# Rounding w2 later on VectorE, and adding b1 with two 32-row matmuls

## What was changed

The rounding of w2 (`quantise_weights(1)`, two VectorE instructions) moves from ahead of `choose(0)` to behind `combine_g(0)`. The six rows of b1 are laid out twice over: the first half of the columns at partitions 0 to 5, the second half at 32 to 37, in a tile of 64 rows by 512; 12 transfers bring them in place of 6. GpSimd writes the parts of 1/scale into both groups of columns of `aug`, which the transposing transfer turns into rows. The two matmuls that add b1 to a tile then take 32 rows each, one at partition 0 and one at partition 32, in place of 128 rows each.

```diff
--- before.py
+++ after.py
@@ -45,6 +45,7 @@
 GR = NB // NG * H
 RE_E, IM_E, RE_O, IM_O = range(4)
 NPART = 6
+Q_ROWS = 32
 FIRST_LATE = NB // NG
 B_SEG = 16
 HQ = 4
@@ -217,11 +218,12 @@
         hid_and_least = [wf[:, k, 0:FF + 1] for k in range(NA)]
         b1_part = sb("b1_part", [NPART * B_SEG, FF // B_SEG], BF16)
         b1_split = sb("b1_split", [NPART * B_SEG, FF // B_SEG], BF16)
-        b1_rows = sb("b1_rows", [P, FF], BF16)
+        b1_rows = sb("b1_rows", [2 * Q_ROWS, FF // 2], BF16)
         parts = sb("parts", [NPART * B_SEG, 2])
         neg_mean = sb("neg_mean", [P, NA])
         xn_bias = sb("xn_bias", [P, NA])
         aug = c_half[:, 0].bitcast(BF16).rearrange("p (a k) -> p a k", a=NA)
+        aug_twice = aug[:, :, 0:2 * Q_ROWS].rearrange("p a (g k) -> p a g k", g=2)
         aug_t = sb("aug_t", [P, NB, NA, P], BF16)
         s_part = sb("s_part", [P, NA])
         s_full = sb("s_full", [P, NA])
@@ -364,7 +366,10 @@
             sp.wait_ge(s["rows_cleared"], 1)
             sp.wait_ge(s["b1_split_made"], 1)
             for k in range(NPART):
-                sp.dma_start(b1_rows[k:k + 1, :], b1_split[k * B_SEG:(k + 1) * B_SEG, :]).then_inc(s["b1_made"], 16)
+                for half in range(2):
+                    row = half * Q_ROWS + k
+                    piece = k * B_SEG + half * B_SEG // 2
+                    sp.dma_start(b1_rows[row:row + 1, :], b1_split[piece:piece + B_SEG // 2, :]).then_inc(s["b1_made"], 16)
 
             def bring_x(n):
                 sp.wait_ge(s["xq_made"], n + 1)
@@ -611,7 +616,7 @@
                     pe.wait_ge(s[f"aug_in{m}"], 16)
                 if t == 0:
                     pe.wait_ge(s["w_quantised"], 2)
-                    pe.wait_ge(s["b1_made"], 16 * NPART)
+                    pe.wait_ge(s["b1_made"], 2 * 16 * NPART)
                     pe.wait_ge(s["g_f_copied"], 2 * NG)
                 if t > 1:
                     pe.wait_ge(s["hid_made"], t - 1)
@@ -619,8 +624,9 @@
                 for c in range(NC):
                     for dst, cols in halves:
                         pe.matmul(dst, xq_t[:, m, j, c, :], w1q[:, c, cols], start=(c == 0), stop=False)
-                for dst, cols in halves:
-                    mm = pe.matmul(dst, aug_t[:, m, j, :], b1_rows[:, cols], start=False, stop=True)
+                for half, (dst, cols) in enumerate(halves):
+                    k_rows = slice(half * Q_ROWS, (half + 1) * Q_ROWS)
+                    mm = pe.matmul(dst, aug_t[k_rows, m, j, :], b1_rows[k_rows, :], start=False, stop=True)
                 mm.then_inc(s["h_done"], 1)
 
             def turn_h(t):
@@ -1191,7 +1197,6 @@
             mean_weights()
             scale_weights()
             quantise_weights(0)
-            quantise_weights(1)
             choose(0)
             multiply(2, (0,))
             dve.wait_ge(s["late_in"], LATE)
@@ -1199,6 +1204,7 @@
             multiply(2, (1,))
             dve.tensor_copy(eye16[:], eye[:]).then_inc(s["consts"], 1)
             combine_g(0)
+            quantise_weights(1)
             part_b1()
             copy_g_spectrum(0)
             multiply(3)
@@ -1460,13 +1466,13 @@
                     pool.wait_ge(s[f"aug_in{n - 1}"], 16)
                 pool.wait_ge(s["aug_cleared"], 1)
                 pool.wait_ge(s["s_full_made"], n + 1)
-                pool.tensor_tensor(aug[:, :, 0:3], s_full[:].unsqueeze(2).broadcast_to([P, NA, 3]), ones[:], ALU.mult).then_inc(s["s_hi_made"], 1)
+                pool.tensor_tensor(aug_twice[:, :, :, 0:3], s_full[:].unsqueeze(2).unsqueeze(3).broadcast_to([P, NA, 2, 3]), ones[:].unsqueeze(2).broadcast_to([P, NA, 2, 3]), ALU.mult).then_inc(s["s_hi_made"], 1)
                 pool.wait_ge(s["s_hi_made"], n + 1)
                 pool.tensor_tensor(s_part[:], s_full[:], aug[:, :, 0], ALU.subtract).then_inc(s["s_part_made"], 1)
                 pool.wait_ge(s["s_part_made"], n + 1)
-                pool.tensor_tensor(aug[:, :, 3:5], s_part[:].unsqueeze(2).broadcast_to([P, NA, 2]), ones[:, :, 0:2], ALU.mult).then_inc(s["s_mid_made"], 1)
+                pool.tensor_tensor(aug_twice[:, :, :, 3:5], s_part[:].unsqueeze(2).unsqueeze(3).broadcast_to([P, NA, 2, 2]), ones[:, :, 0:2].unsqueeze(2).broadcast_to([P, NA, 2, 2]), ALU.mult).then_inc(s["s_mid_made"], 1)
                 pool.wait_ge(s["s_mid_made"], n + 1)
-                pool.tensor_tensor(aug[:, :, 5], s_part[:], aug[:, :, 3], ALU.subtract).then_inc(s["aug_made"], 1)
+                pool.tensor_tensor(aug_twice[:, :, :, 5], s_part[:].unsqueeze(2).broadcast_to([P, NA, 2]), aug_twice[:, :, :, 3], ALU.subtract).then_inc(s["aug_made"], 1)
 
             def add_b2(n):
```

## The computation

```python
q, k, v = layernorm(x) @ Wq.T + bq, ctx @ Wk.T + bk, ctx @ Wv.T + bv     # 16 heads of 16
corr = irfft(rfft(q) * conj(rfft(k))).mean(axis=-1)     # per batch and head, 512 delays
weights, delays = top_k(corr, 6)
w = softmax(weights)
x = x + (sum of v rolled by each delay, weighted by w) @ Wo.T + bo

def weight_quant(w):                       # ternary: -1, 0, 1
    scale = 1.0 / clip(mean(abs(w)), 1e-5)
    return clip(round(w * scale), -1, 1) / scale
def bitlinear(x, w, b):
    return act_quant(rmsnorm(x)) @ weight_quant(w).T + b
x = x + bitlinear(gelu(bitlinear(layernorm(x), w1, b1)), w2, b2)         # 256 -> 1024 -> 256
```

## The kernel as it stood

| | before |
|---|---|
| measured, median of 2 | 156.28 us (155.78 to 156.79) |
| profiled execution, its time | 154.86 us |
| its span | 153.3 us |
| TensorE matmuls busy | 140.5 us (92%) |
| VectorE busy | 122.9 us (80%) |
| ScalarE busy | 94.0 us (61%) |
| GpSimd busy | 85.6 us (56%) |
| idle of VectorE until the spectrum of g, first pair | 7.03 us, until 66.25 us |
| turn of g, first pair / second pair (8 matmuls each) | 1.62 us / 1.07 us |
| GELUs (L831), waits for L623 in all | 0.2 us |

### One profiled run, no edit

The page is one execution under the profiler, slowest core; times in us unless marked ns, Lnnn a source line. Parts: engine busy times, 40 slices in busy tenths (PEclk is TensorE's granted clock), DMA queues, the critical chain, the costliest instruction groups (busy, mean ns, idle before and its releaser), DMA issues.

```text
span 153.3 us, 2497 instructions
## 1 busy us (share of the span) xinstructions
PE 140.5 (92%) x737; PEld 97.8 (64%) x742; DVE 122.9 (80%) x316; ACT 94.0 (61%) x188; POOL 85.6 (56%) x152
## 2 busy tenths in 40 slices
PE   6799899999999669999999999899999699999882
PEld 2444797649645369675857987558666357566671
DVE  1879987999999994027479699998999979897971
ACT  3024758868520403321121793999999999999990
POOL 3046079969321750089956045695982566747771
PEclk9999999999999975899999999999999999999999
DMA  5999999505910069000000007703593996996972
GB/s 153 337 361 360 373 350 370 156 0 84 169 21 0 0 100 168 13 2 0 2 0 6 0 0 135 105 0 73 103 137 71 170 202 127 227 169 130 197 211 86
DMA packets 30321, 19.80 MB, mean 129 GB/s; under 512 B 17122, under 2 KB 29283, under 8 KB 30308
## 3 DMA queue, kind: packets, MB, share of 16 engines
q1 hardware_dynamic: 26084, 15.45, 36.9%
q0 software_dynamic: 4224, 4.19, 19.1%
HBM read 9.40 MB, written 2.10 MB: 75 GB/s over the span
## 4 chain that ended last, share of the span: by engine, by line
PE 29%; ACT 10%; DVE 9%; DMA 8%; issue 6%; SPq 2%; POOL 1%; POOLq 0%; ACTq 0%; DVEq 0%
PE psum L590 7%; DMA res<-b_all 5%; PE psum L487 5%; PE psum L431 4%; DMA kv_f<-kv_f 3%; PE psum L603 2%; DVE hmax L1212 2%; PE psum L500 2%; ACT x_f L840 2%; ACT xq L821 2%; ACT prod L840 2%; PE psum L621 2%; PE psum L523 2%; PE psum L649 1%; ACT wf L831 1%
## 5 line engine op out<-in xcount | busy, mean ns | idle before, releaser
L487 PE MATMUL psum<-wkv,c_f 128*128 128x512 f32 x56 | 25.4, 594 | 0.0
L1212 DVE TENSOR_REDUCE hmax<-wf 128x1 f32<-128x1025 f32 x16 | 19.4, 1215 | 0.9 <-ACT wf L831 0.9
L742 ACT COPY kv_f<-psum 128x512 f32<-128x512 f32 x16 | 9.2, 583 | 17.6 <-PE psum L487 14.8
L649 PE MATMUL psum<-w2q,kv_f 128*128 128x256 f16 x128 | 16.5, 273 | 2.7 <-DMA kv_f<-kv_f 1.7
L831 ACT ACTIVATE wf<-psum,xdeq 128x1024 f32<-128x1024 f32 x16 | 17.6, 1122 | 0.2 <-PE psum L623 0.2
L621 PE MATMUL psum<-w1q,xq_t 128*128 128x512 f16 x64 | 16.4, 379 | 0.7 <-issue 0.5
L487 PEld LDWEIGHTS psum<-wkv,c_f 128*128 128x128 f32 x56 | 10.3, 190 | 10.2 <-issue 10.0
L649 PEld LDWEIGHTS psum<-w2q,kv_f 128*128 128x128 f16 x128 | 11.9, 98 | 6.9 <-DMA kv_f<-kv_f 2.3
L500 PE MATMUL psum<-wq,x_f 128*128 128x256 f32 x64 | 15.1, 381 | 0.0
L603 PE MATMUL psum<-wo,out_t 128*128 128x256 f32 x64 | 14.9, 384 | 0.0
L590 PE MATMUL psum<-fold_signal,out_f 128*128 128x256 f32 x64 | 14.7, 381 | 0.0
(11 more groups left out here) (166 smaller groups left out, 316.2 us busy)
## 6 DMA issues: line engine op xcount, KB each, us to landing
ctx_in<-in_ctx SPq DMA_DIRECT2D x4, 512.0 KB, 7.2
res<-in_x SPq DMA_DIRECT2D x4, 512.0 KB, 6.2
res<-bo_all POOLq DMA_DIRECT2D x4, 512.0 KB, 6.9
res<-b_all POOLq DMA_DIRECT2D x4, 512.0 KB, 6.3
out<-res SPq DMA_DIRECT2D x16, 128.0 KB, 2.5
wf<-in_w_t SPq DMA_DIRECT2D x1, 1024.0 KB, 9.1
wf<-in_w_t SPq DMA_DIRECT2D x2, 512.0 KB, 11.0
wkv<-in_wkv_t SPq DMA_DIRECT2D x1, 512.0 KB, 6.2
```

The lines of the kernel that those rows point to most:

```text
L487: mm = pe.matmul(bank(K_BANKS + ft), c_f[:, c, ft * P:(ft + 1) * P], wkv[:, c, :], start=(c == 0), stop=(c == NC - 1))
L649: mm = pe.matmul(psum[:, Y_BANKS + t % 2, 0:D], hq_t[:, t % HQ, k, :], w2q[:, k, :], start=(k == 0), stop=(k == NK - 1))
L1212: dve.tensor_reduce(hmax[:, j:j + 1], hid_and_least[j], AX.X, ALU.max, apply_absolute_value=True).then_inc(s["hmax_made"], 1)
```

## Forecast, written ahead of the run

Around the change TensorE was taken to be bound by VectorE; wait 2.9, spectrum matmuls 2.3 and turn of g 0.5 gave 156.3 - 5.7 = 150.6 us. Predicted 150.7 us, 8 times in 10 between 148.7 and 153.2.

## Measured

New time over old: 0.9729, so faster.

| | before | after |
|---|---|---|
| measured, median | 155.44 us (10 runs, 153.36 to 157.74) | 149.79 us (11 runs, 149.23 to 150.75) |
| profiled execution, its time | 154.86 us | 149.79 us |
| its span | 153.3 us | 147.9 us |
| mean granted clock over the span | 0.978 | 1.00 |
| TensorE matmuls busy | 140.5 us | 138.2 us (93%) |

The change is faster: the ratio of the times is 0.9729, with a 95% interval of 0.969 to 0.9768. The medians are 5.65 us apart, more than this ratio says, because this ratio and those further down leave out the runs of before that lie over 1.5% above its fastest; of the nine left out among the 19 runs of before in the experiments, eight have the lowest mean clocks of TensorE (0.963 to 0.978).

What follows compares the result with a forecast made beforehand.

Steps and rivals of the forecast that it cites:

- The wait: TensorE ahead of the turn of g: with w2 rounded later its wait for the choice goes, 2.9 us.
- The clock: Behind the wait, if the clock stays up: 32 spectrum matmuls 2.3 us less, turn of g 0.5 us less.
- The rounding lands where VectorE was idle anyway: w2 rounding, about 2 us, fits VectorE's 7 us idle for the spectrum of g and ends before that spectrum is there.
- All that follows moves up as a whole: After the moved rounding: no load from memory is under way, so what follows should move up as a whole.
- The paired b1 matmuls: b1 matmuls on separate rows overlap, halving 0.43 us; some 3 us of TensorE over 16 tiles, uncounted as ScalarE sets pace.
- The sum: The wait and clock gains together take 5.7 us off the chain: 156.3 to 150.6 us.
- The way to no gain that was feared: Feed-forward part: thinner TensorE falls to half clock for one 8 us stretch, giving back about 5 us: 156 us.

## Afterwards

### Why the prediction was right

The main cause of the gain is the place of the w2 rounding. Ahead of the choice of the six best delays of the first two batches, its two VectorE steps (2.17 and 0.69 us) held the choice back; TensorE, which needs it for the turn of g (8 small matmuls), idled 2.87 us for it, and the clock fell to 0.50 (1.2 GHz) behind the idle time. With the rounding moved alone the kernel took 149.84 us, against 149.79 with the whole change and 154.93 to 155.44 for the kernel before.

The two halves of the gain can be told apart with a kernel that keeps the rounding ahead of the choice and only lets TensorE multiply zeros through the wait. They are read from one stretch of each trace: from the start of the last projection ahead of the turn of g (`q_spectra(2, 1)`) to the first matmul of `kv_spectrum(3, 0)`. The last column runs from that matmul to the end of the span.

| kernel | stretch | us | from there to the end |
|---|---|---|---|
| before | 50.31 to 62.97 | 12.66 | 90.33 |
| b1 part alone, rounding in its old place | 51.32 to 63.79 | 12.47 | 90.11 |
| matmuls of zeros in the wait | 51.47 to 60.88 | 9.41 | 90.62 |
| rounding moved alone | 50.97 to 57.58 | 6.61 | 90.22 |
| whole change | 51.26 to 57.86 | 6.60 | 90.04 |

The lines at both ends of the stretch, for the kernel before, the matmuls of zeros and the whole change:

```profile
50.31 1.89 PE L500 MATMUL psum<-wq,x_f 128*128 128x256 f32 x8
...
62.97 1.88 PE L487 MATMUL psum<-wkv,c_f 128*128 128x512 f32 x4
```

```profile
51.47 1.89 PE L500 MATMUL psum<-wq,x_f 128*128 128x256 f32 x8
...
60.88 1.88 PE L487 MATMUL psum<-wkv,c_f 128*128 128x512 f32 x4
```

```profile
51.26 1.89 PE L505 MATMUL psum<-wq,x_f 128*128 128x256 f32 x8
...
57.86 1.88 PE L492 MATMUL psum<-wkv,c_f 128*128 128x512 f32 x4
```

The kernel with the zeros saves 3.25 us (12.66 - 9.41). Of these 0.15 are wait, since the turn of g began 4.77 us after the start of the stretch in the kernel before and 4.62 us with the zeros; 3.1 are the clock. Taking the wait away saves 2.81 more (9.41 - 6.60); all that follows keeps its length to within 0.6 us. The span falls only 5.4 us, since the opening, which the change does not touch, happened to be shorter in the profiled execution of before: the same projection began there at 50.31 us, and at 50.97 to 51.47 in the other four.

Point by point:

- The wait, said to be worth 2.9 us: right. It measured 2.81 in the traces, and 2.8 in the times (152.63 with the matmuls of zeros, 149.84 with the rounding moved).
- The clock, said to be worth 2.8 us (2.3 in the 32 spectrum matmuls behind the wait, 0.5 in the turn of g): right in kind; the size was low by the traces and high by the times. In the profiled executions it measured 3.1 us: those 32 matmuls fell from 6.44 to 3.88 us and the turn of g from 1.62 to 1.07. In the medians it measured 2.3 us (154.93 to 152.63), and about 1.2 us by the ratio of the times (0.9923). The kernel before lost a different amount from run to run: mean clock and time were 0.997 and 152.94 us in one run, 0.963 and 157.13 us in another; of its executions only one with 0.978 was traced, so where the others lost it is not shown. Of the clock the Trainium skill (TensorE: Matmul & The Clock Gate, Part 1) says that the slow state is the default and that activity releases it. The traces agree: with the choice as late and the same transfers, 12 matmuls whose sums nobody reads left the clock at 1.00.
- The rounding lands where VectorE was idle anyway: right. Its wait for the spectrum of g shrank from 7.03 to 1.74 us, so there was still room.
- All that follows moves up as a whole: right, to within the 0.6 us of the table.
- The paired b1 matmuls, said to spare TensorE some 3 us in all, none of it counted since ScalarE sets the pace: the saving was wrong, and the count was right for another reason than the one given: there was no saving for ScalarE's pace to hide, and whether it would have hidden one is not tested. The two matmuls do overlap (0.32 us in place of 0.43 on the chain), but a tile of `up` takes as long as it did: its start at 114.74 us and the next block of matmuls at 116.03 before, 109.86 and 111.14 after, so 1.29 and 1.28 us. L623 and L629 are the b1 matmuls before and after, L621 and L626 the other matmuls of `up`:

```profile
114.74 1.03 PE L621 MATMUL psum<-w1q,xq_t 128*128 128x512 f16 x4
115.60 0.59 PE L623 MATMUL psum<-b_rows,aug_t 128*128 128x512 bf16 x2
116.03 1.89 PE L603 MATMUL psum<-wo,out_t 128*128 128x256 f32 x8
```

```profile
109.86 1.03 PE L626 MATMUL psum<-w1q,xq_t 128*128 128x512 f16 x4
110.82 0.39 PE L629 MATMUL psum<-b_rows,aug_t 32*128 32x512 bf16 x2
111.14 2.00 PE L608 MATMUL psum<-wo,out_t 128*128 128x256 f32 x8
```

The weight loads of TensorE (PEld), before and after, show where it went:

```profile
115.39 0.31 PEld L623 LDWEIGHTS psum<-b_rows,aug_t 128*128 128x128 bf16 x2
```

```profile
119.44 0.09 PEld L629 LDWEIGHTS psum<-b_rows,aug_t 32*128 32x128 bf16 x2 [0.42 <-issue]
119.77 0.55 PEld L626 LDWEIGHTS psum<-w1q,xq_t 128*128 128x128 f16 x4 [0.23 <-issue]
```

Before, the loads of the pair ran under the matmuls ahead of them. With 32 rows they stand idle 0.42 us first, 6.8 us over the 16 pairs, and the 128-row loads behind them 0.23 us. The Trainium skill (TensorEngine Tiling (Array Packing), Key Properties) says that changing the tiling mode drains TensorE; the trace agrees, as each pair's matmuls begin 0.96 us after their tile's first and not 0.86. With the b1 part alone the kernel took 154.95 us, beside 154.93 before.

The sum, 5.7 us, lies next to the 5.65 us between the medians, in part by luck: against the 19 runs of the kernel before beside the experiments (median 154.93 us) the gain is 5.1 us, and in the traces' stretch it is 6.06 (12.66 - 6.60). The time came out 0.9 us under the 150.7 forecast, since the forecast started from 156.28 us, the median of two runs, where ten gave 155.44. The way to no gain that was feared, a fall of the clock in the feed-forward part, did not come: the mean clock of the changed kernel's runs was 0.996 to 1.00.

### What to carry to other kernels

A wait of TensorE in front of a dense run of matmuls can cost about twice its length (here 2.87 us of wait, and 6.06 us in the stretch around it): look at the granted clock behind it, and price the clock apart from the wait by letting TensorE multiply zeros through the gap. Work of another engine that nothing needs soon belongs in that engine's own later idle time, not ahead of the step that TensorE waits for. Splitting small matmuls by rows between full-height ones gained nothing here: the pair took 0.11 us less, and began 0.10 us later behind its full-height neighbours.

### What the runs showed of the hardware

- The kernel before scatters by its clock. Over its 19 runs beside the experiments, three with a mean clock of 0.963 or 0.964 took 157.13 to 158.09 us, six with 0.978 took 154.73 to 155.94, nine with 0.987 to 0.989 took 153.31 to 155.30, and one with 0.997 took 152.94. That last one is near the 152.63 us of the kernel with the matmuls of zeros. The changed kernel's runs lie within 1.6 us of each other.
- The first step of the w2 rounding took 1.28 us in its new place and 2.17 us in the old one, on the same 128x2048 elements. In the old place GpSimd's addition of a bias row to kv_f ran beside it (1.39 us from 45.20 us); in the new one GpSimd did nothing. The two other kernels with the old place show 2.24 us beside the same addition, the other one with the new place 1.28. No run here moved that GpSimd step alone, so its part in it is not shown.
